# First attention of a macaron transformer on one core: q and k stored over all 128 partitions, the wait for the stores moved into the next stage, and the row maxima split one pair later

### What is the reference?

```python
q = jnp.einsum('bse,pe->bsp', emb, W1).reshape(B, H, S, D)
k = jnp.einsum('bse,pe->bsp', emb, W2).reshape(B, H, S, D)
v = jnp.einsum('bse,pe->bsp', emb, W3).reshape(B, H, S, D)
q = _rope(q)
k = _rope(k)
scores = jnp.einsum('bhqd,bhkd->bhqk', q, k).astype(jnp.float32) / math.sqrt(H)
attn = jax.nn.softmax(scores, axis=-1).astype(v.dtype)
out = jnp.einsum('bhqk,bhkd->bhqd', attn, v)
out = jnp.swapaxes(out, 1, 2).reshape(B, S, P)
return _row_linear(out, Wo)
```

```python
x = x + 0.5 * _L0_ffn_ref(_layernorm(x, axis=-1), ...)
x = x + _L0_attn_ref(_layernorm(x, axis=-1), ...)
...
```

### What was edited?

The stores of q and k go as four transfers per group, one for each of the four planes (high and low part of either half), each from all 128 partitions, where they were eight transfers from 16 partitions with all four planes. The buffers of these stores and of v lie at the end of the arena, where the next stage has nothing, and their semaphores live over both stages; `qkv0` no longer waits for the stores at its end, and `attn0` waits for them before the loads of the last two batches. Within `attn0`, GpSimd splits the maxima of a head one step later (after the next pair of low parts), the transposition and its reading follow one step later, after the next head's fourth score, and the turned scores and the products with v lag 10 and 16 steps where they lagged 8 and 14.

```diff
--- before.py
+++ after.py
@@ -102,7 +102,9 @@
         plain = sb("plain", [P, F_ELEMS], F32)
         psum = ctx.enter_context(nc.psum_tensor("psum", [P, 8, 512], F32))
 
-        common = {n: ctx.enter_context(nc.semaphore(n)) for n in ("consts", "x_in", "x_next", "x_rest", "out")}
+        common = {n: ctx.enter_context(nc.semaphore(n)) for n in ("consts", "x_in", "x_next", "x_rest", "out",
+                                                                       "qk0_st0", "qk0_st1", "qk0_st2", "qk0_st3",
+                                                                       "v0_st0", "v0_st1")}
 
         LN_SEMS = "ln_stat ln_mv ln_var ln_rstd xn"
 
@@ -742,6 +744,7 @@
             wo_hi, wo_lo = R.take(2, D), R.take(2, D)
             w_hi, w_lo = R.take(KD, 3 * D), R.take(KD, 3 * D)
             xT_hi, xT_lo = R.take(2, KD, SEQ), R.take(2, KD, SEQ)
+            R.at = R_ELEMS - 12288
             out = R.take(4, 4, SEQ)
             v = R.take(2, 2, TT, QT0, 2 * D0)
             xn = F.take(2, TT, D)
@@ -755,7 +758,7 @@
             v_ps = psum[:, 6:8, :].rearrange("p a (t d) -> p (a t) d", d=D)
             wo_ps = psum[:, 5, :]
             SEMS = ("raw tables sel w_ps w_hi w_lo " + LN_SEMS + " ln_shift xT_ps xT_hi xT_lo ab_ps by_cos by_sin"
-                    " sum hi lo v_ps v_hi v_lo st0 st1 st2 st3 vst0 vst1")
+                    " sum hi lo v_ps v_hi v_lo")
 
         NG2 = 2 * NBATCH
         HT0 = SEQ // H0
@@ -787,10 +790,9 @@
             for n in range(NG2):
                 b, kind = divmod(n, 2)
                 sp.wait_ge(S["lo"], n + 1)
-                for c in range(8):
-                    rows = slice(c * D0 // 2, (c + 1) * D0 // 2)
-                    sp.dma_start(qk0_d[b, kind, c].rearrange("a i t -> i a t"), A.out[rows, n % 4].bitcast(F32)
-                                 ).then_inc(S[f"st{n % 4}"], 16)
+                for a in range(4):
+                    sp.dma_start(qk0_d[b, kind, :, a].rearrange("c i t -> c (i t)"),
+                                 A.out[:, n % 4, a].bitcast(F32)).then_inc(common[f"qk0_st{n % 4}"], 16)
                 if kind == 1:
                     sp.wait_ge(S["v_lo"], 2 * (b + 1))
                     for odd in range(2):
@@ -798,11 +800,7 @@
                             rows = slice(odd * HT0, (odd + 1) * HT0)
                             sp.dma_start(v0_d[b, odd::2, c2].rearrange("t s j d -> s t (j d)"),
                                          A.v[rows, b % 2, c2].rearrange("s t j d -> s t (j d)").bitcast(F32)
-                                         ).then_inc(S[f"vst{b % 2}"], 16)
-            for i in range(4):
-                sp.wait_ge(S[f"st{i}"], 128 * NG2 // 4)
-            for i in range(2):
-                sp.wait_ge(S[f"vst{i}"], 64 * NBATCH // 2)
+                                         ).then_inc(common[f"v0_st{b % 2}"], 16)
 
         def qkv0_gpsimd(pool, S):
             A = Qkv0
@@ -851,14 +849,14 @@
 
             def hi(n):
                 at, slot = n % 3, n % 4
-                act.wait_ge(S[f"st{slot}"], 128 * (n // 4))
+                act.wait_ge(common[f"qk0_st{slot}"], 64 * (n // 4))
                 act.wait_ge(S["sum"], 2 * (n + 1))
                 nc.scalar.activation(A.out[:, slot, 0:2], A.by_cos[:, at], ACT.Copy).then_inc(S["hi"], 1)
 
             def v_hi(b):
                 to, src = v0_move(b)
                 act.wait_ge(S["v_ps"], b + 1)
-                act.wait_ge(S[f"vst{b % 2}"], 64 * (b // 2))
+                act.wait_ge(common[f"v0_st{b % 2}"], 64 * (b // 2))
                 for c2 in range(2):
                     nc.scalar.activation(to[:, c2, :, 0:D0], src[:, c2], ACT.Copy).then_inc(S["v_hi"], 1)
 
@@ -1030,6 +1028,7 @@
             v = R.take(NV, QT0, 2 * D0 + 2)
             pT_hi, pT_lo = R.take(NPT, SEQ), R.take(NPT, SEQ)
             on_hi, on_lo = R.take(QT0, D), R.take(QT0, D)
+            assert R.at <= R_ELEMS - 12288
             prob = F.take(NP, SEQ)
             o_sb = F.take(2, SEQ)
             o_all = F.take(2, QT0, D)
@@ -1044,13 +1043,13 @@
                     + " ".join(f"v{i}" for i in range(NV)))
 
         NH0, NG0 = NBATCH * H0, NBATCH * S0
-        LS0, LA0 = 8, 14
+        LS0, LA0 = 10, 16
         TAIL0 = LA0 + 20
 
 
         S_ITEM, M_ITEM = {}, {}
         for head in range(NH0 + 1):
-            for kind in (0, 1, 2, "m", 3):
+            for kind in (0, 1, 2, 3, "m"):
                 if kind == "m" and head:
                     M_ITEM[head - 1] = len(S_ITEM) + len(M_ITEM)
                 elif kind != "m" and head < NH0:
@@ -1061,6 +1060,11 @@
             for n in range(NH0):
                 b, h = divmod(n, H0)
                 at = n % A.NQ
+                if n == (NBATCH - 2) * H0:
+                    for i in range(4):
+                        sp.wait_ge(common[f"qk0_st{i}"], 64 * NG2 // 4)
+                    for i in range(2):
+                        sp.wait_ge(common[f"v0_st{i}"], 64 * NBATCH // 2)
                 both = [qk0_d[b, kind, :, :, :, h * HT0:(h + 1) * HT0].rearrange("c a i s -> (a i) c s")
                         for kind in range(2)]
                 q, k = (w[:, at].bitcast(F32).rearrange("p (c s) -> p c s", c=8) for w in (A.q, A.k))
@@ -1097,7 +1101,7 @@
             for g in range(NG0 + LS0 + 3):
                 e = g - LS0 - 3
                 n, i = divmod(g, QT0)
-                if i == 0 and 1 <= n <= NH0:
+                if i == 1 and 1 <= n <= NH0:
                     shift(n - 1)
                 if 0 <= e < NG0 and e % 2:
                     to, at = (slice(e % n - 1, e % n + 1) for n in (A.NPT, A.NP))
@@ -1187,7 +1191,7 @@
                     nc.vector.tensor_reduce(A.neg_max[:, n % 3, i:i + 1], A.s_ps[:, at % 2, :], AX.X, ALU.max,
                                             negate=True).then_inc(S["s_read"], 1)
                 n, i = divmod(g, QT0)
-                if i == 2 and 1 <= n <= NH0:
+                if i == 3 and 1 <= n <= NH0:
                     read_shift(n - 1)
                 n, i = divmod(g - LA0 - 1, QT0)
                 if i == QT0 - 1 and 0 <= n < NH0:
```

### Where does the old version spend its time?

One profiled execution on the slowest core, in us unless ns is written; L12 is line 12 of the kernel. 1 busy time (PEld: TensorE's weight loads), 2 busy tenths in 40 slices (PEclk: granted clock), 3 DMA queues, 4 the chain that ended last, 5 costly groups with the idle time before them and its releaser, 6 DMA issues. The chain is left out here.

```text
span 3176.2 us, 48930 instructions
## 1 busy us (share of the span) xinstructions
PE 2798.0 (88%) x16752; PEld 2342.8 (74%) x16752; DVE 2190.2 (69%) x4063; ACT 1790.8 (56%) x3490; POOL 1566.9 (49%) x1412
## 2 busy tenths in 40 slices
PE   7999987499997999984999677799999999996997
PEld 6898876266655889873888565577777777776886
DVE  6533457388885633348887687688888888886884
ACT  3444444277774444443554333688888888874553
POOL 3211148499994310142232577567766666672321
PEclk9999999699998999996999898899999999998998
DMA  5357428743431146521000466422222222201001
GB/s 181 134 214 290 168 65 193 185 97 90 94 87 63 41 172 236 198 80 69 1 0 1 159 243 261 128 71 71 71 71 71 69 72 68 67 21 55 0 1 53
DMA packets 275570, 334.15 MB, mean 105 GB/s; under 512 B 158871, under 2 KB 203159, under 8 KB 268439
## 3 DMA queue, kind: packets, MB, share of 16 engines
q1 hardware_dynamic: 263830, 236.10, 25.1%
q0 software_dynamic: 11520, 95.24, 8.1%
HBM read 215.51 MB, written 115.74 MB: 104 GB/s over the span
## 5 line engine op out<-in xcount | busy, mean ns | idle before, releaser
L141 PE MATMUL psum<-rounded 128*128 128x512 f32 (+3 forms) x1728 | 629.5, 364 | 116.8 <-DVE x L1637 32.7
L2171 POOL TENSOR_TENSOR plain<-plain 128x512 f32<-128x512 f32 x512 | 516.7, 1041 | 249.0 <-DVE plain L2224 249.0
L142 PE MATMUL psum<-rounded 128*128 128x512 f32 (+3 forms) x1728 | 610.4, 353 | 0.0
L143 PE MATMUL psum<-rounded 128*128 128x512 f32 (+3 forms) x1728 | 609.2, 353 | 0.0
L141 PEld LDWEIGHTS psum<-rounded 128*128 128x128 f32 (+1 forms) x1728 | 340.1, 197 | 161.7 <-issue 85.8
L555 DVE TENSOR_TENSOR rounded<-plain,rounded 128x512 fp32r<-128x512 f32 x272 | 187.8, 691 | 382.7 <-ACT rounded L372 375.2
L2187 ACT ACTIVATE plain<-psum,plain 128x512 f32<-128x512 f32 x512 | 353.8, 691 | 165.9 <-DVE plain L2214 165.5
L2214 DVE TENSOR_REDUCE plain<-psum 128x1 f32<-128x512 f32 x512 | 351.6, 687 | 134.2 <-PE psum L2265 121.8
L143 PEld LDWEIGHTS psum<-rounded 128*128 128x128 f32 (+1 forms) x1728 | 338.8, 196 | 34.8
L1359 POOL TENSOR_TENSOR plain<-plain 128x256 f32<-128x256 f32 (+1 forms) x132 | 157.4, 1210 | 406.1 <-DVE plain L1563 381.2
L142 PEld LDWEIGHTS psum<-rounded 128*128 128x128 f32 (+1 forms) x1728 | 340.1, 197 | 22.7
(11 more groups left out here) (213 smaller groups left out, 5977.9 us busy)
## 6 DMA issues: line engine op xcount, KB each, us to landing
rounded<-qk_d SPq DMA_DIRECT2D x640, 64.0 KB, 2.1
qk_d<-rounded SPq DMA_DIRECT2D x40, 1024.0 KB, 5.3
rounded<-qk_d SPq DMA_DIRECT2D x256, 128.0 KB, 2.6
qk_d<-rounded SPq DMA_DIRECT2D x128, 128.0 KB, 2.9
y_sorted<-plain SPq DMA_DIRECT2D x19, 512.0 KB, 3.7
plain<-x_sorted SPq DMA_DIRECT2D x18, 512.0 KB, 11.1
v_d<-rounded SPq DMA_DIRECT2D x32, 256.0 KB, 3.9
rounded<-v_d SPq DMA_DIRECT2D x64, 128.0 KB, 2.6
```

Source lines behind the costliest of these rows:

```text
L141: nc.tensor.matmul(out_, w_hi, v_hi, start=start, stop=False)
L142: nc.tensor.matmul(out_, w_hi, v_lo, start=False, stop=False)
L143: return nc.tensor.matmul(out_, w_lo, v_hi, start=False, stop=stop)
L2171: nc.gpsimd.tensor_tensor(pr, pr, A.r_sum[:, at:at + 1].to_broadcast([P, SEQ]), ALU.mult).then_inc(S["norm"], 1)
```

### What were the times without the change?

| | before |
|---|---|
| median of 3 runs | 3175.6 us (3173.61 to 3175.7) |
| profiled execution | 3178.08 us, span 3176.2 us, granted clock 0.948 |
| busy of the span | PE 88%, VectorE (DVE) 69%, ScalarE (ACT) 56%, GpSimd (POOL) 49% |
| stores of q and k (qk_d<-rounded, 128.0 KB each) | x128, 2.9 us from issue to landing |
| stores of v (v_d<-rounded, 256.0 KB each) | x32, 3.9 us |
| low parts of the probabilities, L1105, GpSimd | x128, 310.2 us busy, 2442 ns each |
| maxima, L1187, VectorE | x256, 171.3 us busy, 682 ns each |

### Faster or slower?

The kernel needs nearly the same time, 0.17% less.

| | before | after |
|---|---|---|
| median of 20 runs | 3175.02 us (3169.86 to 3180.02) | 3169.55 us (3165.44 to 3173.84) |
| ratio, 95% interval | | 0.9983 (0.9977 to 0.9989) |
| profiled execution | 3178.08 us | 3165.44 us, the lowest of its 20 runs |

The change is 5.5 us faster (0.17%), and the prediction was 3138 us. Since the profiled execution after is the lowest of its 20 runs, the difference of the two spans (12.6 us) overstates the gain. Times are therefore taken from medians, and places within a trace only from stretches.

What follows compares the result with a forecast made beforehand. It took the q, k, v stage as held by its stores and attention as tightest on GpSimd. Gains of 10 (stalls), 16 (gap) and 12 us (attention), 38 in all, take 3175.6 to about 3138 us, range 3115 to 3166.

Steps and rivals of the forecast that it cites:

- the form of these stores is slow, and with 128 partitions they cost less engine time: q, k, v stage: stores of sixteen partitions each are slow; from all 128 they cost clearly less DMA engine time.
- so the stores take less time: q, k, v stage: cheaper stores act twice, ending stalls behind full buffers (10 us) and shrinking GpSimd's gap (16 us).
- The stall of ScalarE behind v's buffers: q, k, v stage: ScalarE's 12.5 us wait for v's buffers goes, GpSimd then paces the stage; about 10 us.
- GpSimd's gap between the stages: From GpSimd's last work in q, k, v to its first in attention: 24.5 us shrinks to about 8, saving about 16.
- the 10 + 16 us of the forecast: Store part of the gain: 10 us from stalls behind full buffers, 16 us from GpSimd's gap between the stages.
- nobody waits for landing any more: End of q, k, v stage: only issue of the last batch's stores and the barrier remain in the gap, about 8 us.
- The attention: Attention stage: scores two steps further ahead save perhaps 15 us of GpSimd's maxima wait, lag costs about 3; net 12 us.
- a branch in which the stores keep their rate and only the attention part stays: Between the stages: loads queue behind stores at their old rate, leaving only the attention gain, about 3162 us; no separate chance.
- The other way: Slower case: the new store drains at a lower rate and takes 30 us more, about 3195 us; slower had chance 0.05.
- The risk that was named: New q, k store, eight long DRAM rows, spreads over fewer DMA engines, delays first head, 30 us more; slower chance 0.05.

### Why was the prediction wrong?

**The main cause.** The new store writes each plane (the high or low part of one half of q or k) as eight rows of 32 KB in DRAM, and here such a transfer ran on 8 of the 16 DMA engines. So the stage that makes q, k and v gained nothing, and the 5.5 us come from the attention. The changed kernel with nothing altered but the DRAM side of that store, 128 rows of 2 KB (the attention then reads its rows in another order, and takes as long), took 3143.6 us where the changed kernel takes 3169.6 us. The two were not measured beside each other, but each beside the kernel before, with ratios of 0.9912 and 0.9983, which makes the difference 22 us. Its packets rose by exactly 512, eight completions more for each of the 64 transfers. The Trainium skill, page "DMA: Bandwidth & Descriptors", section "Why a DMA increments its semaphore by 16 and not by 1", states that a transfer uses the largest number of engines, up to 16, that divides the slowest dimension of both sides, and that of a transfer such as these, which the sync engine issues, only the engines in use post a completion. The traces agree: 8 for the eight rows, 16 for the 128.

**The step "the form of these stores is slow, and with 128 partitions they cost less engine time": right.** A packet of 2,048 bytes took 139.9 ns on the mean from 16 partitions and 90.8 ns from 128. The Trainium skill, page "SBUF — State Buffer", section "Door 1: The DMA port swizzle", says that DMA bandwidth depends on how many of the 16 SBUF ports the partitions of a transfer reach; the packet times agree in direction, and no run here measured a port.

**The step "so the stores take less time": wrong, and it carried 26 of the forecast 38 us.** It went from engine time to elapsed time as if the load stayed even over all 16 engines. Shorter packets on half of the engines gave the old rate: 211 GB/s between 485 and 600 us against 216 before, at a share of 0.66 against 0.88. A share of 0.66 looks like room, but it is a mean over 16 engines. The profile has no row for each engine, but the packets give an estimate. In those 115 us the packets of q and k took 723 us in all and those of v 474 us. With the first on eight engines and the second on sixteen, each of the eight is busy for 90 + 30 = 120 us, so it is full, and each of the others for 30 us, a quarter of the time. In line with this, the packets of q and k were never more than 12 at once, where before they were up to 21.

The forecast named three effects. The stall of ScalarE behind v's buffers, forecast to vanish, was 15.0 us after 12.5 us. GpSimd's gap between the stages, forecast at 8 us, was 22.6 us after 24.5 us. The first load came 0.4 us earlier, and counted from the stage's first store 0.7 us later (120.3 us after 119.6 us). On 16 engines the stall was 1.0 us, the gap 10.6 us, and the first load 24.2 us earlier than before the change, about what the 10 + 16 us of the forecast said. That kernel's ratio, 0.9912, puts it at about 3147 us beside a kernel before of 3175.0 us, within the forecast range. So the sum of this part would have been about right on 16 engines.

**The step "nobody waits for landing any more": right but small here.** The last issue ended 3.8 us before the first load; with the wait moved it was 1.2 us. The sync engine is held at the issue while the DMA engines are full (a new store took 1.19 us to issue in the median and 0.57 us at the least), so the end of the issue, which a barrier still waits for, comes nearly as late as the landing. Moving the wait could save 2.6 us, not the 16 us of the gap.

**The attention: right mechanism, a little oversized.** With only the later split of the maxima and the longer lags, the kernel took 3164.3 us beside 3173.9 us, a ratio of 0.9974, 8 us where 12 were forecast. From its first load to its last rounding of an output the attention takes 386.2 to 388.0 us in the five traces with the old steps and 376.1 to 376.7 us in the three with the new ones, whatever the stores do: 10 to 11 us. The forecast took 15 us from GpSimd's wait for the maxima and 3 us back for lag. The wait gave 22.3 us, from 33.8 to 11.5 us, and 11.2 us came back as a new wait of GpSimd for ScalarE's high parts. The forecast counted 8 us of the old wait as filling of the stage; in the trace 13.1 us of it lie in the stage's first 24 us, and nearly all the rest went.

**The sums.** The forecast had a branch in which the stores keep their rate and only the attention part stays. That is what happened. Its time, given as about 3162 us, is 3175.6 - 12 = 3163.6 us by the forecast's own terms, and with an attention part of 8 us it would be about 3168 us. The other way, given as about 3195 us, is 3175.6 + 30 - 12 = 3193.6 us.

**The risk that was named: its mechanism came true, and the attention hid it.** "Spreads over fewer DMA engines" stood in the forecast as the strongest way to the other side, with 30 us, and a slower kernel had a chance of 0.05. The measured 0.17% lies in the band of within 0.2%, which had 0.04. With the attention as before, the new store and the moved wait took 3183.1 us beside 3173.9 us, slower. Against the old form with the same moved wait the new form cost 17.8 us by the medians and 12.3 us by the first load. Two gains stood against it. One is the attention's. The other the forecast did not contain: the buffers' new place, which with the old stores was alone 6.4 us faster (3168.7 beside 3175.1 us). No run shows what the place does for the new stores on eight engines.

**What stays open.** The two halves of the change, each alone, give -8 us (attention, interval -11 to -5) and +11 us (stores and wait, +7 to +16), a sum of about +3 us, and together they gave -5.5 us (-7 to -3). The traces place only part of this: the stage with the new stores takes 120.3 us in the changed kernel and 123.0 us with the attention as before, though its code is the same, and behind the attention, where no run changed anything, eight profiled executions spread over 6.6 us (2181.7 to 2188.3 us). Some microseconds in these medians therefore have no explanation here. Why the place of the buffers matters was not found either. The move changed both the region and the alignment of their start (byte 32,768 of the arena is a multiple of 256, byte 80,000 is not), and no run changed one without the other. A store over 16 engines that leaves the rows in their order was not run.

### What carries over to other kernels?

Before a transfer is reshaped, look at the outermost dimension on both sides, in DRAM as in SBUF. Here eight long rows ran on 8 engines although 128 partitions fed them, and then a low mean DMA share (0.66) stood beside a rate that did not rise (211 GB/s). The packet count of the page tells it at once, by completions per transfer. When stores are the limit, do not count on the whole backlog when you move the wait for them into the next stage: here it saved 2.6 us of a gap of 24.5 us, because their issue is held back as well. And take the rate of a stage from a window that holds this stage alone: over 485 to 600 us the stores on 16 engines seem to run at 240 GB/s, and without the next stage's loads it is 259 GB/s.

### What did the runs show of the hardware that I had not expected?

- A DMA's time at the issuing engine is not its own: four identical stores of v took 3.66 us to issue in the last batch before, 5.37 us behind the new stores, and 3.81 us with these on 16 engines.
- Moving the store buffers within SBUF, with nothing else changed, took the mean packet of 2,048 bytes from 139.9 to 127.6 ns, the rate from 214 to 227 GB/s and the first load from 601.6 to 592.8 us.
- Eight engines moved q and k, beside v on all, at 211 GB/s; the old form on 16 engines made 216 GB/s.
